# One fused transformer layer on one core: the setup stage folded into the attention stage, loads in order of use, and a new order of ScalarE's copies and exponentials

**Trace summary.** One profiled execution on the slowest core, in us unless ns is written; L12 is line 12 of the kernel. 1 busy time (PEld: TensorE's weight loads), 2 busy tenths in 40 slices (PEclk: granted clock), 3 DMA queues, 4 the chain that ended last, 5 costly groups with the idle time before them and its releaser, 6 DMA issues. The chain is left out here.

```text
span 993.8 us, 22335 instructions
## 1 busy us (share of the span) xinstructions
PE 834.2 (84%) x8335; PEld 675.1 (68%) x8335; DVE 755.4 (76%) x2033; ACT 574.5 (58%) x1777; POOL 417.2 (42%) x368
## 2 busy tenths in 40 slices
PE   3059999998999899989998999989999989379465
PEld 0047888777877777777877777777777868356354
DVE  2646867798889888889888998798889957365345
ACT  1236776775677567666765776477657661034422
POOL 1333334334734474347535633654365322124500
PEclk8589999999999999999999999999999999798889
DMA  9440102011310211030000000000000339973286
GB/s 311 129 144 1 65 2 94 13 57 34 117 60 7 73 36 65 3 94 11 2 12 19 8 13 1 20 7 2 1 21 7 109 101 258 215 229 93 79 315 238
DMA packets 50889, 76.17 MB, mean 77 GB/s; under 512 B 10627, under 2 KB 41627, under 8 KB 50784
## 3 DMA queue, kind: packets, MB, share of 16 engines
q1 hardware_dynamic: 34448, 61.30, 19.6%
q10 hardware_dynamic: 10528, 9.37, 3.2%
q0 software_dynamic: 5808, 4.09, 1.5%
HBM read 52.59 MB, written 34.66 MB: 88 GB/s over the span
## 5 line engine op out<-in xcount | busy, mean ns | idle before, releaser
L770 ACT ACTIVATE probs<-sc,neg_max 128x256 f32<-128x256 f32 x512 | 238.0, 499 | 32.4 <-DVE neg_max L904 32.4
L724 ACT ACTIVATE probs_t<-tb 128x512 f32<-128x512 f32 x256 | 139.8, 606 | 180.2 <-PE tb L1354 180.2
L642 POOL TENSOR_TENSOR rope_a<-rope_a,rope_b 128x512 f32<-128x512 f32 x80 | 103.5, 1294 | 284.6 <-DVE rope_b L892 283.8
L898 DVE TENSOR_REDUCE row_max<-sc 128x4 f32<-128x1024 f32 x128 | 155.2, 1213 | 28.9 <-PE sc L1342 28.6
L1354 PE MATMUL tb<-ident,probs 128*128 128x128 f32 x1024 | 138.0, 277 | 1.7 <-ACT probs_t L724 0.9
L1368 PE MATMUL tb<-probs_t,v 128*64 128x256 f32 x1024 | 124.7, 386 | 0.0
L1390 PE MATMUL op<-wo,heads_t 128*128 128x256 f32 x512 | 121.2, 380 | 0.8 <-DVE heads_t L927 0.8
L1354 PEld LDWEIGHTS tb<-ident,probs 128*128 128x128 f32 x1024 | 112.2, 141 | 13.0 <-issue 4.4
L770 ACT ACTIVATION_READ_ACCUMULATOR probs<-sc,neg_max 128x1 f32 x512 | 119.4, 233 | 0.0
L1342 PE MATMUL sc<-k_t,q_t 32*128 32x256 f32 x3072 | 109.8, 288 | 0.0
L201 POOL TENSOR_TENSOR q_t<-rope_a,q_t 128x512 fp32r<-128x512 f32 x64 | 82.1, 1283 | 57.9 <-ACT q_t L746 57.8
(11 more groups left out here) (202 smaller groups left out, 1515.8 us busy)
## 6 DMA issues: line engine op xcount, KB each, us to landing
expert_rows_out<-zero SPq DMA_DIRECT2D x8, 1536.0 KB, 6.6
w_gate_up<-in_w_gate_up SPq DMA_DIRECT2D x16, 768.0 KB, 10.8
gathered<-expert_rows_out SPq DMA_DIRECT2D x8, 1536.0 KB, 8.3
w_down<-in_w_down SPq DMA_DIRECT2D x16, 384.0 KB, 12.9
expert_rows_in<-zero SPq DMA_DIRECT2D x1, 3264.0 KB, 17.1
w_raw<-in_wqkv ACTq DMA_DIRECT2D x12, 256.0 KB, 11.7
mod_b<-modulation ACTq DMA_DIRECT2D x8, 384.0 KB
rows<-expert_rows_in SPq DMA_DIRECT2D x12, 192.0 KB, 5.9
```

Source lines behind the costliest of these rows:

```text
L642: nc.gpsimd.tensor_tensor(rope_a[:, job.par], rope_a[:, job.par], rope_b[:, job.par], ALU.add).then_inc(roped, 1)
L724: nc.scalar.activation(dst, tb[bank][:, :], ACT.Copy).then_inc(drained[bank], 1)
L770: nc.scalar.activation(probs[:, par, i, h], sc[:, h, i], ACT.Exp, bias=neg_max[:, par, h, i:i + 1], accum_out=row_sum[:, par, h, i:i + 1]) ...
L898: nc.vector.tensor_reduce(row_max[:, par, heads], sc[:, heads], AX.X, ALU.max).then_inc(row_max_done, 1)
```

**Timings so far.**

| what | value |
|---|---|
| median of the runs | 1003.65 us (995.44 to 1003.78) |
| profiled execution, own time / span | 995.89 us / 993.8 us |
| TensorE busy | 834.2 us (84%), granted clock 0.956 |
| VectorE, ScalarE, GpSimd busy | 755.4, 574.5, 417.2 us |
| 20 to 40 us of the span: TensorE, VectorE busy | 0.00 and 19.40 us, granted clock 0.50 |
| 400 to 600 us: TensorE, VectorE, ScalarE busy | 184.20, 177.03, 135.86 us, clock 1.00 |
| 800 to 880 us: TensorE busy, DMA share | 59.17 us, 0.68 |
| 880 to 900 us: TensorE busy, DMA share | 14.93 us, 0.90 |
| one chunk of experts in the chain of waits at 907 to 926 us | 3.18 us |

**Task.**

```python
mod = (_silu(L0_c) @ L0_wmod).reshape(L0_c.shape[0], 6, 1, -1)
sa, ca, ga, sb, cb, gb = (mod[:, 0], mod[:, 1], mod[:, 2], mod[:, 3], mod[:, 4], mod[:, 5])
ga = (2 * (ga >= 0) - 1) * jnp.maximum(jnp.abs(ga), 0.25)
gb = (2 * (gb >= 0) - 1) * jnp.maximum(jnp.abs(gb), 0.25)
h = _layernorm(x, axis=-1) * (1 + ca) + sa
x = x + ga * _L0_attn_ref(h, Wq, bq, Wk, bk, Wv, bv, Wo, bo, sinks)   # rope, |i - j| <= 128, sink logit
h = _layernorm(x, axis=-1) * (1 + cb) + sb
x = x + gb * _L0_ffn_ref(h, ...)    # 8 groups, 4 kept; top 6 of 64 experts, 48 slots each; a shared expert
```

**Patch.** The setup function is gone; its work is in the start and the first steps of the attention stage. The conditioning vector arrives already turned, the first row's shift and scale are computed broadcast into PSUM and read from there, and the whole modulation is computed behind the first projections, transposed in step 0 and sent to DRAM. x comes in two parts; the statistics of rows 1 to 7 are taken in steps 0 to 3; weight units 6 to 11 are split in steps 0 to 4, and the low parts are written in place of the raw weights, all by GpSimd. The square root of ScalarE gives way to a Newton iteration on VectorE. In ScalarE's step the widening of the inverse sums comes first, and the copies of heads 3 and 4 come ahead of the second head's exponentials (in the first step of a batch row ahead of the first head's, too). At the end, six instead of four slots of expert weights may be loaded before attention ends, and the row buffer has eight places instead of four, three of which ScalarE's queue loads and the others the SyncE queue, with the slot data behind them.

```diff
+    mod_dram = nc.dram_tensor("modulation", [6, B, M], F32, kind="Internal").ap()
 
...
             k.update(
                 w_hi=sa("w_hi", [P, NU, KM, S], F32R), w_lo=sa("w_lo", [P, NU, KM, S], F32R))
-            proj_end = nc.sbuf_base
             k.update(
-                wo=sa("wo", [P, H * D // P, M]),
+                w_raw=nc.alloc_sbuf_tensor_at("w_raw", [P, NU, KM, S], F32, offset=base + NU * KM * S * 4),
                 bias=sa("bias", [P, NU, 2]), v_bias=sa("v_bias", [P, 2, S]),
                 cos=sa("cos", [P, S]), sin=sa("sin", [P, 2, S]), mod_a=sa("mod_a", [P, 2, M]),
+                h_norm=sa("h_norm", [P, NT, M]), ht_hi=sa("ht_hi", [P, KM, S], F32R), ht_lo=sa("ht_lo", [P, KM, S], F32R),
+                rope_a=sa("rope_a", [P, 2, 2, S]), rope_b=sa("rope_b", [P, 2, 2, S]),
             )
+            proj_end = nc.sbuf_base
+            k.update(wo=sa("wo", [P, H * D // P, M]))
             w = expert_weights(nc, ctx, base, proj_end)
-            setup(nc, t, k, late, xbuf, mod_dram)
             attention(nc, t, k, w, early, late, xbuf, ybuf, mod_dram)
...
+        tri, mask = rs[:, 0, 0:P], rs[:, 1].rearrange("p (i s) -> p i s", i=NT)
...
+        w_mod = k["wo"][:, 0:12].rearrange("p d m -> p (d m)").rearrange("p (k n) -> p k n", k=KM)
+        N_CONST = 7
+        SPLIT_FIRST = 6
+
+        def splits(n):
+
+            return [u for u in range(SPLIT_FIRST, NU) if {6: 0, 7: 0}.get(u, u - 7) == n]
...
+        def load_unit(eng, u):
+            eng.dma_start(k["w_raw"][:, u], t["wqkv"][u].rearrange("(k p) w -> p k w", p=P)).then_inc(w_in[u], 16)
...
                 sp.wait_ge(proj_done, units[NG_ALL - 3, "first"].pj + 1)
+                sp.wait_ge(lo_done, units[NG_ALL - 3, "first"].rope + 1)
                 for a in range(w["first"]):
                     load_weights(sp, t, w, a)
                 sp.wait_ge(op_done, NG_ALL)
                 for a in range(w["first"], w["held"]):
                     load_weights(sp, t, w, a)
 
-            rounds(step, lambda: None, end)
+            def start():
+                wmod = t["wmod"].rearrange("(k p) n -> p k n", p=P)
+                rows_x = t["x"].rearrange("(t p) m -> p t m", p=P)
+                sp.dma_start(cond_t[:].rearrange("p k b -> p (k b)"), t["c"]).then_inc(small_in, 16)
+                sp.dma_start(w_mod[:, :, 0:2 * M], wmod[:, :, 0:2 * M]).then_inc(mod_in, 16)
+                sp.dma_start(x[:, 0:NT], rows_x[:, 0:NT]).then_inc(x_in, 16)
+                sp.dma_start(ident[:], t["ident"]).then_inc(ident_in, 16)
+                for dst, src in (
+                    (k["bias"][:], t["bias"]), (k["cos"][:], t["cos"]), (k["sin"][:], t["sin"]), (mask, t["mask"]),
+                    (k["sink"][:].rearrange("p g r -> p (g r)"), t["sinks"].to_broadcast((P, H))),
+                    (k["v_bias"][:].rearrange("p g w -> p (g w)"), t["v_bias"].to_broadcast((P, 2 * S))),
+                    (tri, t["tri"]),
+                ):
+                    sp.dma_start(dst, src).then_inc(const_in, 16)
+                for u in range(4, SPLIT_FIRST):
+                    load_unit(sp, u)
+                sp.dma_start(w_mod[:, :, 2 * M:], wmod[:, :, 2 * M:]).then_inc(mod_rest_in, 16)
+                for u in range(SPLIT_FIRST, NU):
+                    load_unit(sp, u)
+                sp.dma_start(x[:, NT:], rows_x[:, NT:]).then_inc(rest_in, 16)
+                for dst, src in (
+                    (k["bo"][:], t["bo"].to_broadcast((P, M))),
+                    (k["w_router"][:], t["w_router"].rearrange("(k p) n -> p k n", p=P)),
+                    (k["w_sdown"][:], t["ws_down"]),
+                    (k["slot_base"][:], t["slot_base"].to_broadcast((P, E))),
+                    sp.dma_start(dst, src).then_inc(late["ffn_in"], 16)
+
+                sp.wait_ge(mod_done, 1)
+                sp.dma_start(k["wo"][:], t["wo"].rearrange("(d p) m -> p d m", p=P)).then_inc(late["wo_in"], 16)
+                sp.wait_ge(mod_step, MOD_STEPS + 1)
+                sp.dma_start(mod_dram.rearrange("a b (h c) -> (a b h) c", h=2), mod_t[:]).then_inc(mod_out, 16)
+                sp.wait_ge(mod_out, 16)
+                sp.wait_ge(zeroed, 1)
+                sp.dma_start(xbuf.rearrange("(p n) m -> p n m", p=P),
+                             k["zero"][:].unsqueeze(1).to_broadcast((P, SLOTS // P, ROW))).then_inc(late["zero_out"], 16)
+
+            rounds(step, start, end)
 
...
             def norm_modulate(b):
 
                 pool.wait_ge(h_scaled, 2 * b + 2)
-                if isinstance(b, int) and b == 0:
-                    pool.wait_ge(late["first_mod_in"], 16)
-                else:
-                    pool.wait_ge(mod_a_in, 16 * b)
+                pool.wait_ge(mod_a_in, 16 * b)
...
+            def weights_lo(u):
+                pool.wait_ge(w_hi_done, u + 1)
+                split(nc.gpsimd, k["w_hi"][:, u], k["w_lo"][:, u], k["w_raw"][:, u]).then_inc(w_lo_done, 1)
...
                 if 0 <= b < B - 1 and l == 7:
                     residual(pool, b)
+                for u in splits(n):
+                    weights_lo(u)
 
             def start():
-                nc.gpsimd.memset(early["meta"][:], 0.0).then_inc(meta_cleared, 1)
-                norm_modulate(0)
+                nc.gpsimd.memset(k["zero"][:], 0.0).then_inc(zeroed, 1)
+                for u in range(4):
+                    weights_lo(u)
                 for name in ("K0", "Q0"):
                     rope_add(units["start", name])
                     rope_lo(units["start", name], 0)
                 rope_add(units["start", "Q1"])
+                for u in range(4, SPLIT_FIRST):
+                    weights_lo(u)
+                nc.gpsimd.memset(early["meta"][:], 0.0)
...
+            def weights_hi(u):
+                act.wait_ge(w_in[u], 16)
+                nc.scalar.activation(k["w_hi"][:, u], k["w_raw"][:, u], ACT.Copy).then_inc(w_hi_done, 1)
...
                 if exists(n - 1):
                     for h in range(2):
                         turned_probs(n - 1, h)
-                if exists(n):
+                    widen_inverse(n - 1, 1 - par)
+                if exists(n) and l != 0:
                     exps(n, par, 0)
-                    exps(n, par, 1)
                 if exists(n - 1):
-                    widen_inverse(n - 1, 1 - par)
                     for h in range(2, R):
                         turned_probs(n - 1, h)
+                if exists(n):
+                    if l == 0:
+                        exps(n, par, 0)
+                    exps(n, par, 1)
                 if second and second.kind == "K":
                     rope_hi(second, 1 - par)
                 if exists(n):
...
                 if nxt and l == 2:
+                    if b == 0:
+                        act.wait_ge(stat_step, 2 * STAT_STEPS + (B - 2) * 2 * NT)
                     norm_scale(b + 1)
+                for u in splits(n):
+                    weights_hi(u)
...
             def start():
-                act.wait_ge(preset, 1)
+                for u in range(4):
+                    load_unit(act, u)
+                act.wait_ge(small_in, 16)
+                nc.scalar.activation(cond_e[:], cond_t[:], ACT.Exp, scale=-1.0).then_inc(cond_exp, 1)
+                weights_hi(0)
+                weights_hi(1)
+                act.wait_ge(stat_step, STAT_STEPS)
                 norm_scale(0)
+                weights_hi(2)
+                weights_hi(3)
                 ht_high(0)
                 rope_hi(units["start", "K0"], 0)
                 rope_hi(units["start", "Q0"], 0)
                 rope_hi(units["start", "Q1"], 1)
+                for u in range(4, SPLIT_FIRST):
+                    weights_hi(u)
 
...
-                act.wait_ge(meta_cleared, 1)
                 act.wait_ge(rows_written, 1)
-                for a in range(ROWS):
+                for a in range(ROWS_FIRST):
                     load_rows(act, early, xbuf, a)
-                for q in range(2):
-                    act.dma_start(early["meta"][q * PAIR_ROWS:q * PAIR_ROWS + CAP],
-                                  xbuf.rearrange("(e two s) m -> two s e m", two=2, s=CAP)[q, :, :, M:]).then_inc(early["meta_in"], 16)
...
+            def condition():
+                dve.wait_ge(cond_exp, 1)
+                silu(nc.vector.tensor_scalar_add(cond_e[:], cond_e[:], 1.0))
+                silu.ready()
+                silu(nc.vector.reciprocal(cond_e[:], cond_e[:]))
+                silu.ready()
+                silu(nc.vector.tensor_tensor(cond_s[:], cond_e[:], cond_t[:], ALU.mult))
...
+            def first_stats(tiles):
+                first(*[nc.vector.bn_stats(stats[:, i], x[:, i]) for i in tiles])
+
+            def first_scales(tiles):
+
+                at = slice(tiles[0], tiles[-1] + 1)
+                v, g, r = var[:, at], guess[:, at], k["rstd"][:, at]
+                first.ready()
+                first(*[nc.vector.bn_aggr(mv[:, i], stats[:, i]) for i in tiles])
```

(126 more changed lines are left out.)

191 lines of the change are left out of this document (17 added, 174 removed).

**Predicted.** TensorE was taken to limit steady attention, VectorE close behind, but not the start or experts. 996 - 30 (start) - 10 (attention) - 9 (experts) = 947 us, stated as 949 because earlier runs spread up to 1004; range 933 to 967.

**After the run.** Change in run time: -3.7%.

The changed kernel takes 961.33 us (median of 4 runs, 959.91 to 967.57), the kernel before in the same comparison 1000.21 us: a ratio of 0.9626, 95% interval 0.9559 to 0.9694. The profiled execution of the changed kernel took 962.0 us with a span of 960.0 us, 33.8 us less than the span before.

The account below looks back on a forecast made before the run.

Parts of the forecast that it names:

- 30 were forecast: Start of the kernel: first transposes some 33 to 36 us earlier, less 4 us for put-off work, net minus 30 us.
- First transposes 33 to 36 us earlier: Start: TensorE's 34.8 us idle before the first transposes of normalized rows mostly goes, as one batch row needs fewer loads and statistics.
- Nothing else between them and the scores: Start, between first transposes and first scores: modulation stays in PSUM; no time was charged for the products of all rows.
- 4 us for the work put off into steps 0 to 4: Steps 0 to 4: 14 tiles of statistics, about 6 us of VectorE, and weight splitting return; 4 us charged.
- 10 us for the new order of ScalarE: Attention steps: TensorE's 22.8 us wait for copies of heads 3 and 4 goes, about half returns; minus 10 us.
- the part that returns at the exponentials: Attention steps: next scores need all exponentials, whose end moves up by the widening only (0.64 us); about half the wait returns.
- 9 us in the expert stage: Expert stage: eight row buffers issued ahead remove some 14 us of row loads, but GpSimd soon limits; minus 9 us counted.
- GpSimd's stores soon limit: Expert stage: GpSimd issues two scattered stores a chunk at 2.7 us against TensorE's 3.2, so it soon limits.
- The rival that was named: Attention: ScalarE waits for turned heads, some 1 us in 62 steps; put-off loads stall steps 0 to 4; 1016 us; slower 0.03.

**Why the prediction was right in direction and range, and where its steps missed.**

The prediction was 949 us (933 to 967) and the measured time is 961.33 us: about 39 us were won where 51 were forecast. The sum of its terms, 49 us off a profiled 996, was too high in every term: between the profiled executions 33.8 us were won, 20.4 by the first scores of row 1 where 30 were forecast, 4.3 in the attention steps where it was 10, and 7.5 in the experts where it was 9; 3.8 came unforeseen and 2.2 were lost at the end. The median lies within the range because the range was wide, and one of the four runs (967.57 us) lies just outside of it.

The main cause is the start: 20.4 of the 33.8 us. TensorE's first transposes of normalized rows come at 14.15 us instead of 50.40. With the loads put back in their old order alone, the kernel took 972.51 us and these transposes came at 27.91 us: 13.8 of the 36.3 us are the order of the loads, and 22.5 stay with the merged stage, whose parts were not taken apart. That delay was passed on undiminished (11.2 us at the first scores, 11.0 at the last).

**First transposes 33 to 36 us earlier.** Right: 36.3 us.

**Nothing else between them and the scores.** This is the step that failed most. The prediction counted the modulation as kept in PSUM and gave the products of all rows no time. TensorE needs 7.07 us for them, directly ahead of the first scores, and the first three projection units ran at half the pace, 0.21 us from matmul to matmul instead of 0.12 (before, only the first unit did), for another 2.5 us. With five sixths of the products left out, the kernel took 953.92 us, 7.4 less, of which I estimate about 4 as the products' from the traces (6.1 less 2.2 lost again in row 0); the rest is another pace of the first projections and two fewer indirect stores behind the last scores. Each product has only 8 moving columns, but each loads 128 columns of weights, and weight loads are on record as busy through the whole stretch of the 48 pairs, so the price is there. Two paces stand in it: up to 35.8 us a pair took 0.11 us at a granted clock of 1.00, and behind that 0.2 us, at 0.50 from 36 us on.

**4 us for the work put off into steps 0 to 4.** 6.5 us. The sum had 6 us of statistics on VectorE, and they took 4.8; it had no term for the scales that are made from them. Those of 14 tiles are one chain on VectorE of 6.4 us that stands ahead of the product of the heads, and step 4 alone grew from 9.7 to 13.9 us.

**10 us for the new order of ScalarE.** The mechanism was right for the wait, and the size was not. TensorE's wait for the copies fell from 22.8 us to nothing, and the part that returns at the exponentials is 5.9 us. What the prediction missed is VectorE: of the eight steps of a batch row with FFN work, three win 2.2 us together, and in one (n = 3, from 12.9 to 14.5 us) TensorE waits 1.8 us for VectorE's product of the heads, and the step grows by 1.6. From that product to the next scores it takes 10.7 us before and after the change, so in this step VectorE sets the time, and what TensorE gained ahead of it is lost. TensorE's wait for a projection buffer that VectorE has to read also grew, from 2.4 to 12.6 us. From the first scores of row 1 to the last scores, 4.3 us were won. With the old order put back alone the kernel took 970.50 us; in its trace the attention steps from the first scores to the last are 7.3 us longer, 3 of them regular and most of the rest in three odd steps, and a slower front adds 3.9 that the order has no part in. With the old order in the grown step alone (one run of 955.77 us), that step stayed at 14.5 us, so the order isn't at fault there. With VectorE's chain in front of the product shortened by six instructions (two of three Newton iterations of the second norm left out), TensorE's stand was gone and the time came back behind it (963.18 us in one run): two small VectorE instructions then ran beside GpSimd's and took 1.9 us more, and from the product to the next scores it took 12.6 us in four rows and 14.2 in two. On this the Trainium skill, "SBUF — State Buffer", section "SBUF: two separate sides", says that a VectorE instruction with two inputs in SBUF and a GpSimd instruction that reads SBUF share a pair of ports, that the first to start holds it for its whole length, and that the other waits. By that rule the trace agrees: an addition of 8 elements a partition, with both inputs in SBUF, that takes 0.16 us alone took 1.27 us and ended with the GpSimd instruction that had started 0.03 us ahead of it.

**9 us in the expert stage.** 7.5 us, and the loads of rows went from the chain as forecast: with four row buffers instead of eight alone, the two loads of rows are back in the chain (7.53 and 6.33 us) and the kernel takes 966.98 us; from the first turned rows to the first gathered load it takes 72.5 us instead of 65.5. The sentence that GpSimd's stores soon limit was wrong: from the last chunk's copy to the end of the stores the chain takes 10.8 us in both kernels (926.73 to 937.55, and 890.68 to 901.51), and up to that point TensorE's chunks set the pace at 3.18 us each. What kept the gain below 13.6 us (the two loads, 5.89 and 7.70 us, in the chain before) is the new start of the chunks, where TensorE and VectorE's slot work stand in the chain instead of the loads. That the size came near 9 us is luck, as the limit named was another.

**What was not seen at all.** Between the last scores and the first turned rows 3.8 us were won. Of these 2.6 come before ScalarE's queue issues the loads of rows (56.6 us behind the last scores before, 54.0 after), and 1.2 behind that (8.87 and 7.66 us). ScalarE's queue issued the two loads of slot data there for 6.52 us, and the expert stage began 0.5 us behind them; they now go out on SyncE's queue after the stage has begun. But that won 1.2 us at most: in the changed kernel the stage begins 6.3 us after ScalarE's queue has issued its last load (832.11 to 838.43), and no instruction on record fills this time. What holds it there, and where the 2.6 us come from, stays open. At the very end 2.2 us were lost, but that stretch took 53.8 us before and 53.9 to 57.3 us over the variants of the changed kernel, whatever their edit.

The issue of the slot data, in the kernel before:

```profile
859.98 6.52 ACTq L863 DMA_DIRECT2D meta<-expert_rows_in  x2
```

and in the changed one, behind the first turned rows at 838.43 us:

```profile
840.76 2.19 SPq L1621 DMA_DIRECT2D meta<-expert_rows_in  x2
```

The rival that was named, ScalarE standing for turned heads in each step, did not occur as a loss: in the grown step the copies of heads 3 and 4 start without a wait, and the other steps with FFN work became shorter or stayed.

**What to carry to other kernels.**

- Time at the front of a kernel, where every engine waits in turn, can be worth its full size: with the old loads, 11.2 us at the first scores were still 11.0 at the last. With fewer products, 8.95 us there were 6.8 one row later, so compare a later point too. Load what the first tile needs first, and compute for it alone.
- Work that is put off has a place as well as an amount. Give small products their weight loads in the sum, and keep long chains of small instructions from standing ahead of the one instruction that frees a buffer for the busiest engine.
- A wait that goes away is only won if the next engine in line has room. Compare the periods of the single steps in both traces: here three of eight became shorter and one longer, which the total of a wait does not show. Then look for the stretch that stays the same in both, here 10.7 us from VectorE's product of the heads to the next scores: it names the engine without room.

**What the runs showed of the hardware.**

TensorE's pace at the start was not the one of the profile's clock. The lines below are busy time by stretch (from:to, length, then PE, PEld, DVE, ACT and POOL busy, granted clock, DMA share, GB/s); the first is the changed kernel, in which 256 columns took 0.21 us:

```profile
20.00:25.00 5.00, 2.90 (x12) 2.64 (x12) 1.91 (x6) 0.63 (x1) 2.55 (x2) 1.00 1.10 374
```

and the second the kernel before, in which they took 0.12 us:

```profile
61.00:66.00 5.00, 2.86 (x22) 2.71 (x23) 1.81 (x5) 0.63 (x1) 3.82 (x4) 1.00 0.08 26
```

Both have a granted clock of 1.00, and yet the first pace is that of the lower of the two levels: 256 columns in 0.21 us are 1.2 GHz. With four row buffers, which changes nothing at the front, matmuls started every 0.21 us too, and the same stretch has a granted clock of 0.50:

```profile
20.00:25.00 5.00, 2.90 (x12) 2.64 (x12) 1.91 (x6) 0.63 (x1) 2.54 (x2) 0.50 1.09 366
```

So here the starts of the matmuls are the better witness of the clock than its record. TensorE had worked for 3.67 of the first 10 us in the changed kernel, and waited between the units in both. The Trainium skill, "TensorE: Matmul & The Clock Gate", section "Wait — 56ns, not 53.3ns?", gives a start-to-start time of the columns divided by 1.2 GHz at the lower level, and divided by 2.4 GHz plus about 2.5 ns at the upper, from which 213 and 109 ns are estimated for 256 columns. The trace agrees at the lower level with 0.21 us; at the upper it has 0.12 us, a tenth more, and the measurement decides. Executions of nearly the same front differed in the clock: the 48 products took 6.57 to 7.13 us in five profiles and 10.24 us in one, 0.21 us a pair, where the record again reads 1.00; this accounts for most of the 3.9 us by which that one reached its first scores later.
